# Reordering the prologue and the last stage of a gated cross-attention layer: first weights turned on TensorE, x rows turned among the value products, last attention moved ahead of two output products

### What does this kernel compute?

```python
# x, ctx: (8, 128, 512); mask: (8, 128, 128); w_q, w_k, w_v: (4096, 512); w_out: (512, 4096)
h = rmsnorm(layernorm(x)) * ln_weight
q, k, v = (h @ w_q.T), (ctx @ w_k.T), (ctx @ w_v.T)      # split into 32 heads of 128
p = softmax(where(mask, q @ k.T + position_bias[head], -inf))
attn = layernorm(x) + (p @ v) @ w_out.T
x = x + tanh(g_xattn) * attn
x = x + tanh(g_ffn) * (layernorm(x) @ (w_ffn * scale).T + ffn_bias)
```

### What does the change do?

In the prologue the first weights (K, V and Q of both heads of pair 0, and V of pair 1) are loaded as plain rows. TensorE turns them with four 128-column transposes a unit (steps `WK`, `WV`, `WQ`), and their parts are split out of PSUM by ScalarE and VectorE like those of the context. Only Q and K of the first head of pair 1 stay on the old path. The first K product now stands in the middle of the context's transposes, and the context arrives in five DMAs in place of eight. The transposes of x go in pairs among `V`, `Q` and weight steps; rows with even numbers are scaled on ScalarE and weighed on GpSimd, those with odd numbers are weighed on VectorE as before, and each has its own tile.

In the epilogue the last attention stands ahead of the output projections 6 and 7. The conversion of the last attention weights moves ahead of most of the gating of `acc` on ScalarE and GpSimd. The tail is a part of its own with a counter for each kind of step, with seven `LO` ahead of the first `YT` (five before), six tiles for the normalized rows in place of two, and another order of VectorE's work. The loop's instructions are the same, but for the counts they wait for.

```diff
-    PROLOGUE = ([("CT", b) for b in range(B)] + [("K", 0, 0), ("K", 0, 1), ("V", 0), ("V", 1), ("V", 2)]
-                + [("XT", b) for b in range(B)]
-                + [("Q", 0, 0), ("Q", 0, 1)] + quarters("S", 0) + [("V", 3)]
-                + [("Q", 1, 0), ("Q", 1, 1), ("K", 1, 0), ("K", 1, 1)] + quarters("S", 1))
+    PROLOGUE = ([("WK", 0, 0)] + [("CT", b) for b in range(4)] + [("K", 0, 0)] + [("CT", b) for b in range(4, B)]
+                + [("WV", 0, 0), ("WV", 1, 0), ("K", 0, 1), ("V", 0), ("V", 1), ("V", 2), ("XT", 0), ("XT", 1),
+                   ("WQ", 0, 0), ("V", 3), ("XT", 2), ("XT", 3), ("WK", 1, 0), ("XT", 4), ("XT", 5), ("Q", 0, 0),
+                   ("XT", 6), ("XT", 7), ("Q", 0, 1)]
+                + quarters("S", 0)
+                + [("WQ", 1, 0), ("K", 1, 0), ("WV", 0, 1), ("Q", 1, 0), ("WV", 1, 1), ("Q", 1, 1), ("K", 1, 1)]
+                + quarters("S", 1))
...
-    TAIL = [("LO", b) for b in range(5)] + [("YT", 0)]
+    TAIL = [("LO", b) for b in range(7)] + [("YT", 0), ("LO", 7)]
     for b in range(1, B):
-        TAIL += ([("LO", b + 4)] if b + 4 < B else []) + [("YT", b), ("F", b - 1)]
+        TAIL += [("YT", b), ("F", b - 1)]
     TAIL += [("F", B - 1)]
     EPILOGUE = (PROJECTIONS[:16] + [("TF", j) for j in range(C)] + PROJECTIONS[16:]
-                + [("O", 0), ("O", 1)] + quarters("LA", 0) + [("O", b) for b in range(2, B)]
-                + quarters("LA", 1) + TAIL)
+                + [("O", 0), ("O", 1)] + quarters("LA", 0) + [("O", b) for b in range(2, 6)]
+                + quarters("LA", 1) + [("O", 6), ("O", 7)])
...
-    PROLOGUE_UNITS = [("TK", 0, 0), ("TV", 0, 0), ("TV", 1, 0), ("TQ", 0, 0), ("TK", 1, 0), ("TQ", 1, 0),
-                      ("TQ", 0, 1), ("TK", 0, 1), ("TV", 0, 1), ("TV", 1, 1)]
+    PROLOGUE_UNITS = [("TQ", 0, 1), ("TK", 0, 1)]
...
         @block.sync
-            for b in range(B):
-                sp.dma_start(ctx_tile[b], ctx_rows[b]).then_inc(ctx_landed[b], 16)
-                if b == 3:
-                    load_k(0)
-            load_v(0)
+            def load_rows(kind, heads, pair, landed):
+                w = {"WQ": w_q, "WK": w_k, "WV": w_v}[kind]
+                for s in heads:
+                    first = (2 * pair + s) * P
+                    sp.dma_start(raw_rows(kind, s), w[first:first + P]).then_inc(landed, 16)
+
+            load_rows("WK", [0], 0, row_weights_landed["K0"])
+            for n, (b, end) in enumerate(ctx_batches):
+                sp.dma_start(ctx_tiles[n], ctx_rows[b:end].rearrange("b p d -> p b d")).then_inc(ctx_landed[n], 16)
+            load_rows("WV", [0, 1], 0, row_weights_landed["V"])
...
         @block.gpsimd
+            def weigh_even_row(b):
+                pool.wait_ge(even_row_scaled, b // 2 + 1)
+                nc.gpsimd.tensor_tensor(x_tile[b], x_tile[b], ln_row, ALU.mult).then_inc(even_row_ready, 1)
...
+            normalize_probs(H - 1, [0])
             transposed_probs_lo(H - 2, 0)
+            normalize_probs(H - 1, [1])
             transposed_probs_lo(H - 2, 1)
-            normalize_probs(H - 1)
...
-            for b in range(4):
-                start_x1(b)
+            start_x1(0)
             transposed_probs_lo(H - 1, 0)
             transposed_probs_lo(H - 1, 1)
-            start_x1(4)
-            start_x1(5)
+            for b in range(1, 4):
+                start_x1(b)
             for j in range(B // 2):
                 attention_lo(("LA", 1, j), H - 1)
-            for b in range(6, B):
+            for b in range(4, B):
                 start_x1(b)
...
         @block.scalar
-            for b in range(4):
-                gate_acc(b)
+            gate_acc(0)
             for half in range(2):
                 transposed_probs_hi(H - 1, half, epi.done(("LA", 0, 2 * half + 1)))
-                gate_acc(4 + half)
+            for b in range(1, 6):
+                gate_acc(b)
+            attention(epi, "LA", 1)
             for b in range(6, B):
                 gate_acc(b)
-            attention(epi, "LA", 1)
...
         @block.tensor
+            def transpose_rows(step, landed):
+                pe.wait_ge(evacuated, pro.fillable(step))
+                pe.wait_ge(*landed)
+                transpose_chunks(banks[pro.bank(step)],
+                                 lambda c: raw_rows(step[0], step[1])[:, c * P:(c + 1) * P]).then_inc(bank_full, 1)
...
             for j in range(B // 2):
                 scores(pro, 1, j)
 
+            pe.wait_ge(w_ready, pro_units.done(("TK", 0, 1)))
...
         @block.vector
+            for b in range(4):
+                add_gated(b)
+                tail_stats(b)
+                if b >= 1:
+                    tail_norm(b - 1)
+            split_y_lo(0)
+            add_gated(4)
+            tail_norm(3)
+            add_gated(5)
+            split_y_lo(1)
+            tail_stats(4)
+            add_gated(6)
+            finish(0)
+            tail_norm(4)
+            split_y_lo(2)
+            add_gated(7)
+            for b in range(1, B):
+                if b + 4 < B:
+                    tail_stats(b + 4)
+                finish(b)
+                if b + 4 < B:
+                    tail_norm(b + 4)
+                if b + 2 < B:
+                    split_y_lo(b + 2)
```

More of the change, by code:

```diff
@@ L121, in flamingo_layer @@
     epi = Part(EPILOGUE, len(PROLOGUE) + LOOPS * len(BODY), pro.splits[-1] + LOOPS * body.splits[-1])
+    tail = Part(TAIL, epi.first_step + len(EPILOGUE), 0)
     pro_units = Part(PROLOGUE_UNITS, 0, 0)
@@ L176, in flamingo_layer @@
         biases = scores_area[:, 2:4, :].rearrange("p a (b k) -> p (a b) k", k=P)
-        ctx_tile = [scores_area[:, b, :] for b in range(4)] + [raw[:, n, :] for n in (6, 7, 0, 1)]
+        ctx_tiles = [scores_area[:, 0:1, :], scores_area[:, 1:2, :], scores_area[:, 2:4, :], raw[:, 6:8, :],
+                     raw[:, 0:2, :]]
+        ctx_batches = [(0, 1), (1, 2), (2, 4), (4, 6), (6, 8)]
+        x_tile = ([scores_area[:, b, :] for b in range(4)] + [rows[:, 0, :], rows[:, 1, :]]
+                  + [raw[:, 6, :], raw[:, 7, :]])
         x_again = [raw[:, b, :] for b in range(B)]
@@ L181, in flamingo_layer @@
         out_rows = [raw[:, b, :] for b in range(B)]
+        y_tile = [rows[:, 0, :], rows[:, 1, :]] + [scores_area[:, n, :] for n in range(4)]
         attn_part = sb("attn_part", [P, 2, 2, P], F32)
@@ L262, in flamingo_layer @@
         norm_ready = sem("norm_ready")
+        rows_added = sem("rows_added")
+        y_hi_ready = sem("y_hi_ready")
+        y_split = sem("y_split")
+        finished = sem("finished")
         y_ready = sem("y_ready")
@@ L283, in target @@
                 return [t[:, :, n * P:(n + 1) * P] for t in wfT] + [four]
+            if kind == "WV":
+                return [t[:, :, n * P:(n + 1) * P] for t in wvT] + [four]
+            if kind in ("WQ", "WK"):
+                return [*(wqT if kind == "WQ" else wkT)] + [four]
             if kind == "V":
@@ L301, in weight_unit, with y_target @@
             return source, flat, *(wqT if kind == "TQ" else wkT)
+        def y_target(b):
+            return [t[:, :, b * P:(b + 1) * P] for t in ctxT] + [
+                banks[tail.bank(("YT", b))][:, :].rearrange("p (c n) -> p c n", c=C)]
         def blocks(part, step):
@@ L634, in _ @@
-            weight_hi(pro_units, ("TV", 0, 0))
-            weight_hi(pro_units, ("TV", 1, 0))
             split_hi(pro, ("K", 0, 0))
+            for b in range(4, B):
+                split_hi(pro, ("CT", b))
+            split_hi(pro, ("WV", 0, 0))
+            split_hi(pro, ("WV", 1, 0))
             split_hi(pro, ("K", 0, 1))
-            sqrts(0)
+            sqrt_of_var(0)
             split_hi(pro, ("V", 0))
-            normalize_x(0)
+            sqrt_of_rms(0)
             normalize_x(1)
+            scale_even_row(0)
@@ L651, in _ @@
+            scale_even_row(6)
+            split_hi(pro, ("V", 3))
             split_hi(pro, ("XT", 2))
-            normalize_x(6)
-            weight_hi(pro_units, ("TQ", 0, 0))
             split_hi(pro, ("XT", 3))
[L655 to L658, removed]
+            split_hi(pro, ("WK", 1, 0))
+            split_hi(pro, ("XT", 4))
+            split_hi(pro, ("XT", 5))
@@ L666, in _ @@
+            split_hi(pro, ("WV", 0, 1))
             exps(0, [1])
[L667 to L670, removed]
+            split_hi(pro, ("Q", 1, 0))
+            split_hi(pro, ("WV", 1, 1))
+            normalize_x(4)
+            normalize_x(6)
+            split_hi(pro, ("Q", 1, 1))
             weight_hi(pro_units, ("TQ", 0, 1), pro.done(("Q", 1, 1)))
+            split_hi(pro, ("K", 1, 1))
@@ L766, in tail_rows, with split_y_hi @@
                 act.wait_ge(norm_ready, b + 1)
-                nc.scalar.activation(rows[:, b % 2, :], acc[:, b, :], ACT.Identity,
+                if b >= 6:
+                    act.wait_ge(bank_full, tail.done(("YT", b - 6)))
+                nc.scalar.activation(y_tile[b % 6], acc[:, b, :], ACT.Identity,
```

(77 more changed lines are left out.)

244 lines of the change are left out of this document (125 added, 119 removed).

### What did one profiled run look like?

One profiled execution on the slowest core, in us unless ns is written; L12 is line 12 of the kernel. 1 busy time (PEld: TensorE's weight loads), 2 busy tenths in 40 slices (PEclk: granted clock), 3 DMA queues, 4 the chain that ended last, 5 costly groups with the idle time before them and its releaser, 6 DMA issues.

```text
span 910.8 us, 17336 instructions
## 1 busy us (share of the span) xinstructions
PE 883.3 (97%) x5072; PEld 780.7 (86%) x5072; DVE 649.5 (71%) x1259; ACT 441.3 (48%) x1221; POOL 494.3 (54%) x442
## 2 busy tenths in 40 slices
PE   7788999999999999999999999999999999999888
PEld 6677989889898989889898988989898988989766
DVE  5877868677676867767686867767686876768574
ACT  4645625454453535354462545455353545446632
POOL 2237546556564656565564655656464655555940
PEclk9799999999999999999999999999999999999889
DMA  9443655352626344362725435262724435253302
GB/s 253 75 94 76 117 92 95 66 93 66 106 52 122 68 84 91 61 98 69 115 52 104 86 71 97 60 102 52 132 58 90 90 63 92 72 113 93 82 12 82
DMA packets 422786, 79.57 MB, mean 87 GB/s; under 512 B 405616, under 2 KB 409712, under 8 KB 422768
## 3 DMA queue, kind: packets, MB, share of 16 engines
q1 hardware_dynamic: 422768, 79.34, 44.3%
HBM read 60.43 MB, written 18.87 MB: 87 GB/s over the span
## 4 chain that ended last, share of the span: by engine, by line
PE 90%; DVE 4%; ACT 2%; POOL 2%; issue 1%; SPq 1%; DMA 0%; DVEq 0%; ACTq 0%; POOLq 0%
PE bank L796 76%; PE bank L825 6%; PE bank L826 6%; PE bank L787 1%; SPq L325 0%; ACT xT L570 0%; POOL wvT L452 0%; POOL pT L464 0%; DVE acc L1273 0%; DVE stats L1288 0%; POOL acc L538 0%; DMA raw<-in_ctx 0%; DVE neg_max L1021 0%; ACT qkT L570 0%; DVE found_max L1018 0%
## 5 line engine op out<-in xcount | busy, mean ns | idle before, releaser
L796 PE MATMUL bank<-wvT,ctxT 128*128 128x256 f32 x1536 | 187.2, 283 | 0.2 <-DVE attn_sum L1038 0.2
L796 PEld LDWEIGHTS bank<-wvT,ctxT 128*128 128x128 f32 x1536 | 185.6, 192 | 0.5 <-DVE attn_sum L1038 0.4
L796 PE MATMUL bank<-xT,wqT 128*128 128x512 f32 x768 | 180.8, 391 | 1.5 <-POOL wkT L452 1.5
L796 PE MATMUL bank<-ctxT,wkT 128*128 128x512 f32 x768 | 180.2, 390 | 0.0
L796 PEld LDWEIGHTS bank<-ctxT,wkT 128*128 128x128 f32 x768 | 144.7, 189 | 30.1
L796 PEld LDWEIGHTS bank<-xT,wqT 128*128 128x128 f32 x768 | 143.6, 189 | 30.9 <-DVE scores_area L1012 1.7
L796 PE MATMUL bank<-woT,attnT 128*128 128x512 f32 x720 | 166.2, 390 | 0.0
L991 DVE TENSOR_TENSOR qkT<-bank,qkT 128x512 fp32r<-128x512 f32 x128 | 86.2, 683 | 100.6 <-ACT qkT L570 100.6
L796 PEld LDWEIGHTS bank<-woT,attnT 128*128 128x128 f32 x720 | 134.2, 188 | 27.2
L613 ACT ACTIVATE scores_area<-scores_area,neg_max 128x128 f32<-128x128 f32 x256 | 99.5, 390 | 40.5 <-DVE neg_max L1021 40.4
L570 ACT ACTIVATE qkT<-bank 128x512 fp32r<-128x512 f32 x128 | 75.7, 592 | 81.8 <-PE bank L796 79.2
(11 more groups left out here) (80 smaller groups left out, 1322.9 us busy)
## 6 DMA issues: line engine op xcount, KB each, us to landing
blocked_probs<-rows SPq DMA_DIRECT2D x64, 256.0 KB, 2.0
pT_f<-blocked_probs SPq DMA_DIRECT2D x256, 64.0 KB, 2.6
raw<-in_L_xattn_w_k SPq DMA_DIRECT2D x64, 128.0 KB, 3.1
raw<-in_L_xattn_w_v SPq DMA_DIRECT2D x64, 128.0 KB, 3.0
raw<-in_L_xattn_w_q SPq DMA_DIRECT2D x64, 128.0 KB, 3.1
raw<-in_L_xattn_w_out SPq DMA_DIRECT2D x128, 64.0 KB, 2.4
acc<-in_x SPq DMA_DIRECT2D x4, 512.0 KB, 5.7
pos<-in_L_xattn_position_bias SPq DMA_DIRECT2D x16, 128.0 KB, 2.2
```

The costliest lines, as they stand in the source:

```text
L796: last = nc.tensor.matmul(bank, stationary[s], moving[t], start=(m == 0), stop=(m == n - 1))
```

### How fast was the old version?

| what | before |
|---|---|
| median of 3 runs | 912.04 us (911.14 to 912.67) |
| profiled execution | 912.59 us, its span 910.8 us |
| TensorE matmul busy | 883.3 us, 97% of the span |
| VectorE, ScalarE, GpSimd busy | 649.5, 441.3, 494.3 us |
| chain that ended last | TensorE 90%, VectorE 4%, ScalarE 2%, GpSimd 2% |
| mean granted TensorE clock | 0.984 of full speed |

### Faster or slower?

Change in run time: +0.45%.

The changed kernel takes 916.83 us (median of 5 runs, 913.12 to 918.29) against 912.67 us (911.14 to 913.27): the ratio is 1.0045, with an interval from 1.0032 to 1.0059. It is slower, by about 4.2 us. Its profiled execution took 916.83 us with a span of 915.0 us, also 4.2 us more than the 910.8 us of before.

A forecast was written before the change was run, and what follows sets the result against it. The prediction took TensorE, busy 97% of the span, to bound the kernel. From 912 us it took 6 us for the prologue and 8 us for the tail, giving 898 us, between 892 and 907.

The forecast's parts named there:

- Together 10.2 us can go: Prologue: 7.4 us around x's transposes, 0.7 us of a slow Q product and a 2.10 us DMA wait can go.
- Eight transposes of weights for 4.9 us: Prologue: eight new weight transposes on TensorE add about 4.9 us at 0.61 us each; 6 us net gain expected.
- The wait of 1.50 us at the loop's start: Wait for the next K weights, claimed to stay at 1.50 us because their order after the last products is the same.
- The forecast that nothing in the loop changes: Loop: it keeps its instructions, so only when it begins and how long the tail takes can change.
- waits and slow matmuls of 11.3 us: Tail: waits of 7.0 us plus 4.3 us of slow matmuls, of which 8 us were expected to go.
- The 4.3 us of slow matmuls in the tail: Tail: thirty products take 8.58 us against 7.0, and the first twelve linear ones 5.49 against 2.8.
- The other side: Prologue hand-over waits, transposes costing 4.9 us and VectorE's tail order cancel the gains: about 917 us; slower had chance 0.05.
- GpSimd's later bias: Part of the slower case: GpSimd's bias, made later, may hold the first scores; no separate size given.

The follow-up runs named there:

- best order found: Changed kernel plus prologue, softmax, tail and first-round moves, statistics of x rows 4 to 7 earlier, turned rows ahead of value and Q products: 895.24 us, ratio 0.9816.
- both prologue moves with the softmax order: Changed kernel with first K product behind the context, x's statistics ahead, and first heads' softmax work ahead of Q-weight splits and Q's high part: 907.13 us.

### Why was the prediction wrong?

The prediction gave 898 us: 6 us less in the prologue, 8 us less in the tail. The changed kernel took 916.83 us, 4.2 more than before. The main cause is the prologue: with the changed prologue alone the kernel took 918.68 us against 912.90, and with the changed tail alone 910.70 us. In the prologue the loop waits for a chain that starts with the statistics of x, and the new order let them begin at 23.5 us in place of 18.9.

- **"Together 10.2 us can go" in the prologue was the step that failed.** It counted TensorE's waits and slow matmuls as if a new order of TensorE's work could fill them. (Less the 4.9 us for new transposes that is 5.3 us, not the 6 that were expected.) But the waits for turned rows of x ended a chain on other engines, and the change made that chain longer. The first K product, put in the middle of the context's transposes, held back the splits of the context into high and low parts on ScalarE and VectorE (VectorE idle from 10.8 to 16.0 us); the second K product waited for these; and the statistics of x stood behind its split. The loop began 5.0 us later (73.15 against 68.17 us). With the statistics alone put ahead the kernel took 910.94 us; with the K product alone put behind the context 911.61 us; with both 909.21 us. Either move undoes the loss.
- **Part of that loss is TensorE's clock.** In the profile of the changed kernel the first half of a Q product ran at a granted clock of 0.50 (1.2 GHz) behind a wait of 2.56 us and took 5.49 us; in another profile of the same prologue it took 3.03 us, and the loop began at 70.70 us. (The kernel before had a low clock in this stage too, 0.53 from 32 to 40 us.) With both moves, also at full clock, it began at 65.69 us, so 5.0 us are the order's. How often the clock falls there from run to run stays open.
- **Eight transposes of weights for 4.9 us were priced too high.** From start to start one unit takes 0.36 us (33.58 to 33.94), so eight take about 2.9 us. What the step left out was larger: loaded as rows, the weights leave the DMA queue free, and the loads of x begin at 5.1 us, not 13.2. In the best order found, putting the weights back on the old path (block DMAs, VectorE's transposes) cost 9.0 us (904.23 against 895.24 us). The idea was good and its order hid it.
- **The wait of 1.50 us at the loop's start was to stay; it fell to 0.21 us**, but a wait that the prediction did not look at grew: that of the first round's scores, from 2.72 to 3.65 us, and the product behind them took 1.2 us more. Together the first round lost 2.1 us. The forecast that nothing in the loop changes held for the other 13 rounds only.
- **The tail: waits and slow matmuls of 11.3 us, of which 8 were to go. The mechanism was right and its size was off, 3.0 us in place of 8.** The two waits at the last attention, of 2.31 and 1.07 us, shrank to 0.70 and 0.51. But the wait of 3.60 us ahead of the linear products only fell to 3.05, and the first product stayed slow (5.46 us). One-column products on VectorE, the first of which took 2.94 us beside GpSimd's additions, and splits of the turned rows that stood behind them, held the linear layer. From the start of the last value products to the end, the changed kernel takes 76.9 us (79.9 before). With those products on ScalarE alone it takes 72.6 us, with the splits put ahead alone 71.2, with both 69.6. That is 10.3 us less than before, so 8 us were there.
- **The 4.3 us of slow matmuls in the tail were a clock too, and not a fixed price.** Where thirty products took 8.58 us and the first linear one 5.49, the granted clock was 0.50 (862 to 864 and 878 to 882 us). With the changed prologue and the same tail as before, another profile shows 7.09 and 4.32 us for them.
- **The other side was named, 917 us: waits at hand-overs in the prologue and VectorE's order in the tail.** These came true. The number was met by luck: it was made of 4.9 us for the transposes, no gain from waits and nothing from the tail, where the runs show about 2.9 us for the transposes, a longer chain of x, 2.1 us lost in the first round and 3.0 us won in the tail. GpSimd's later bias, which it also named, did not hold the first scores (0.46 us of wait, 0.47 before). It got a chance of 5%, though the trace of before showed that the waits for turned rows were for VectorE, which was busy 9.53 us of the ten from 20 to 30 us and 9.00 of the next ten. That was a reason to read the order of VectorE and ScalarE, instruction by instruction, before giving so little.

The Trainium skill, page "SBUF — State Buffer", section "Who interferes with whom", says that a VectorE instruction with two SBUF inputs contends with a GpSimd instruction that reads SBUF, and that the second to issue waits. The trace agrees that the two contend: the one-column product with two inputs in SBUF took 2.94 us beside GpSimd, the reciprocal with one input took 0.13 us, and the large addition with one input in PSUM 0.73 us. It shows more than a wait for the instruction issued before it: the product came at 871.43 us and waited also for an addition that began at 872.0 us and a multiplication that began at 873.26.

### What carries over to other kernels?

When an engine waits for a chain on other engines, new filler work on the waiting engine moves the wait; follow the chain to its first late instruction, and look at what stands ahead of it in the order of each engine. A step that is moved earlier takes its helpers on the other engines with it, and they stand ahead of everything behind them: here the statistics of x put ahead gave 5.9 us, the K product put back behind the context 5.2, and both 7.6. Where VectorE and GpSimd work at the same time, look for tiny VectorE instructions with long durations (here one column in 2.94 us), and try them on an engine that isn't held: on ScalarE they gave 4.8 us. And before slow matmuls or a late stage are priced from one profile, look at the granted clock there: here it alone moved a stage by 2.5 us between two profiles of the same order.

### What did the runs show of the hardware that was not expected?

- A one-column VectorE product waited through several GpSimd instructions issued back to back, not just through the one that ran when it came: it began at 871.43 us, during the third of four additions, and ended at 874.37, when GpSimd had done the fourth (to 873.35) and a multiplication (to 874.36). It isn't always so: in five profiles of kernels with this product and these additions it took 2.90 to 2.94 us, in two 0.69 and 0.67 us (the changed tail alone, and both prologue moves with the softmax order). In the first of these two it ended at 866.54 us, where the fourth addition began (866.5). What decides it stays open.
- Behind the same wait (2.56 and 2.55 us), with the same order of work, TensorE's granted clock fell in one profile and not in another. Below are two windows each (start and end us, length, TensorE busy, instructions, granted clock, DMA share, GB/s), of the changed kernel and of the run with the splits ahead, whose prologue is the same.

```profile
40.00:42.00 2.00, 0.00 (x0) 0.84 0.94 148
42.00:44.00 2.00, 1.83 (x4) 0.50 0.76 121
```

```profile
40.00:42.00 2.00, 0.00 (x0) 1.00 0.81 129
42.00:44.00 2.00, 1.63 (x7) 1.00 0.90 142
```

  At 0.50 (1.2 GHz) half a Q product took 5.49 us, at 1.00 (2.4 GHz) 3.03 us, and the loop began at 73.15 or 70.70 us. One profile of this prologue can thus be 2.5 us off another, and the verdicts above go by medians of the times. What decides it stays open.
- The first K product took 4.50 us where it began at 10.85 us, though the granted clock shows 1.00 there, and 3.02 us at 12.43 us behind four more units of transposes and no wait. A later start isn't the reason: with the changed prologue alone it began at 12.13 us and took 4.55. In the profile with the statistics put ahead it began at 10.26 us behind a like wait (1.57 us), took 4.62 us, and the granted clock shows 0.59 from 10 to 12 us and 0.55 from 12 to 14. The half clock is thus the likely reason in the changed kernel too, but its own profile doesn't show it.
